# Another border between early and late row tiles, and deeper row and weight rings, in an attention and expert kernel

**Trace summary.** The page is one execution under the profiler, slowest core; times in us unless marked ns, Lnnn a source line. Parts: engine busy times, 40 slices in busy tenths (PEclk is TensorE's granted clock), DMA queues, the critical chain, the costliest instruction groups (busy, mean ns, idle before and its releaser), DMA issues.

```text
span 386.7 us, 10942 instructions
## 1 busy us (share of the span) xinstructions
PE 322.7 (83%) x3549; PEld 255.1 (66%) x3549; DVE 323.9 (84%) x1230; ACT 232.7 (60%) x574; POOL 232.7 (60%) x310
## 2 busy tenths in 40 slices
PE   3458989999999999999999998889878679899930
PEld 1336767777777776776777775656768569898920
DVE  6567789989999999999999999997899749787860
ACT  2303566675684684774865865638656458787830
POOL 4842363665685675765755856557647626666672
PEclk9999999999999999999999999999999989999975
DMA  7541261322422413422333434102555565676400
GB/s 204 144 148 43 87 193 56 117 82 92 148 59 91 131 58 93 124 59 93 118 87 103 120 90 135 37 10 72 160 147 142 141 177 166 172 192 168 132 32 6
DMA packets 34823, 42.82 MB, mean 111 GB/s; under 512 B 5481, under 2 KB 25197, under 8 KB 33232
## 3 DMA queue, kind: packets, MB, share of 16 engines
q1 hardware_dynamic: 32464, 37.77, 34.8%
q0 software_dynamic: 2304, 4.37, 3.3%
HBM read 30.65 MB, written 11.66 MB: 109 GB/s over the span
## 4 chain that ended last, share of the span: by engine, by line
PE 40%; DVE 31%; issue 11%; DMA 7%; ACT 4%; POOL 3%; SPq 2%; DVEq 0%; POOLq 0%; ACTq 0%
DVE nmf L1222 10%; PE S L910 4%; PE ST L923 4%; PE O L944 4%; PE S L905 3%; DMA out_x<-zo,x_all 3%; DVE res L1210 2%; PE MB L958 2%; PE S L903 2%; DVE x_all L1314 2%; PE S L900 2%; DMA w1s<-in_w1x 2%; PE S L1104 2%; PE O L1119 2%; PE MA L979 2%
## 5 line engine op out<-in xcount | busy, mean ns | idle before, releaser
L1222 DVE TENSOR_REDUCE nmf<-S 128x2 f32<-128x512 f32 (+1 forms) x192 | 130.4, 681 | 16.4 <-PE S L903 7.6
L683 ACT ACTIVATE p<-ST 128x1024 f32<-128x1024 f32 x64 | 65.5, 1023 | 26.3 <-PE ST L923 25.8
L501 POOL TENSOR_SCALAR_AFFINE_SELECT p<-p 128x512 f32<-128x512 f32 x64 | 41.1, 643 | 51.9 <-ACT p L687 51.2
L592 POOL DMA_INDIRECT out_x<-zo,x_all x39 | 39.3, 1007 | 31.8 <-DVE zo L1677 13.2
L497 POOL TENSOR_SCALAR_AFFINE_SELECT p<-p 128x512 f32<-128x512 f32 x64 | 40.9, 640 | 21.9 <-ACT p L683 21.5
L910 PE MATMUL S<-aug 126*128 126x128 bf16 x512 | 51.3, 224 | 0.0
L910 PEld LDWEIGHTS S<-aug 126*128 126x128 bf16 x512 | 40.9, 100 | 3.7
L905 PE MATMUL S<-causal,identb 128*128 128x256 bf16 x128 | 36.4, 284 | 7.8 <-DVE nmf L1222 7.4
L521 POOL DMA_INDIRECT xs_rows<-x_all,pos x32 | 32.7, 1021 | 15.2 <-DVE x_all L1371 9.3
L944 PE MATMUL O<-p,vaug 128*32 128x256 f32 x512 | 41.1, 390 | 0.6 <-POOL p L497 0.3
L923 PE MATMUL ST<-aug 128*128 128x256 bf16 x256 | 38.5, 272 | 1.1 <-ACT p L683 0.6
(11 more groups left out here) (185 smaller groups left out, 821.4 us busy)
## 6 DMA issues: line engine op xcount, KB each, us to landing
w1s<-in_w1x SPq DMA_DIRECT2D x39, 259.0 KB
qk_parts<-qkp SPq DMA_DIRECT2D x16, 384.0 KB
aug<-qk_parts SPq DMA_DIRECT2D x32, 192.0 KB
aug<-qk_parts SPq DMA_DIRECT2D x32, 128.0 KB
x_all<-xs_rows SPq DMA_DIRECT2D x39, 67.0 KB, 2.3
aug<-qk_parts SPq DMA_DIRECT2D x32, 64.0 KB
w_tab<-in_w2t SPq DMA_DIRECT2D x8, 256.0 KB
out_x<-zo,x_all POOLq DMA_INDIRECT x39
```

What stands on the lines that cost most here:

```text
L501: g.affine_select(out=v, in_=v, compare_op=ALU.is_ge, fill=0.0, base=0, pattern=[[0, 4], [1, P]], channel_multiplier=-1).then_inc(s["sel1" ...
L592: g.indirect_dma_start(out=out.rearrange("b t d -> (b t) d"), out_offset=bass.IndirectOffsetOnAxis(ap=xs[:, q, TOK:TOK + 1].bitcast(U32), ...
L683: a.activation(p0[:, gr % 2], ST0[:, :, :], ACT.Exp, scale=SCALE).then_inc(s["exp0"], 1)
L1222: v.tensor_reduce(dst, S[:, n % 2].rearrange("p (j n) -> p j n", j=k), op=ALU.max, axis=AX_X, negate=True).then_inc(s["red"], 1)
```

**Old kernel.**

- median of 3 runs: 388.88 us (386.77 to 390.05)
- profiled execution, its own time: 388.51 us
- its span: 386.7 us
- mean granted TensorE clock: 0.977
- PE busy: 322.7 us (83%)
- DVE busy: 323.9 us (84%)
- ACT busy: 232.7 us (60%)
- POOL busy: 232.7 us (60%)
- DMA, mean over the span: 111 GB/s

**Reference program.**

```python
def _L0_attn_ref(x, WQ, WK, WV, WO):
    Q = jnp.einsum('bsd,hkd->bhsk', x, WQ)
    K = jnp.einsum('bsd,hkd->bhsk', x, WK)
    V = jnp.einsum('bsd,hkd->bhsk', x, WV)
    scores = jnp.einsum('bhqd,bhkd->bhqk', Q, K) / math.sqrt(d_k)
    scores = jnp.where(causal, scores, -jnp.inf)
    probs = jax.nn.softmax(scores, axis=-1)
    attn = jnp.einsum('bhqk,bhkv->bhqv', probs, V)
    return jnp.einsum('bhsv,hdv->bsd', attn, WO)

def _L0_ffn_ref(input_features, centroids, ln_g, ln_b, w1, b1, w2, b2):
    x = input_features.reshape(-1, Df)
    aff = x @ centroids.T
    assign = jnp.argmax(aff, axis=1)
    order = jnp.argsort(assign)
    xs = x[order]
    es = assign[order]
    alpha = jax.nn.sigmoid(jnp.take_along_axis(aff[order], es[:, None], axis=1))
    y = jnp.zeros_like(xs)
    for e in range(nE):
        h = _layernorm(xs, ln_g[e], ln_b[e])
        h = jax.nn.relu(h @ w1[e].T + b1[e])
        ye = xs + h @ w2[e].T + b2[e]
        y = y + jnp.where((es == e)[:, None], ye, 0.0)
    out_sorted = alpha * y + (1.0 - alpha) * xs
    inv = jnp.argsort(order)
    return out_sorted[inv].reshape(Bf, Sf, Df)

x = L0_attn_x
x = x + _layernorm(_L0_attn_ref(_layernorm(x, axis=-1), ...), axis=-1)
x = x + _layernorm(_L0_ffn_ref(_layernorm(x, axis=-1), ...), axis=-1)
return x
```

**Patch.** The early tiles are cut from 12 batches: 17 early and 22 late tiles. Most of their table moves from attention steps 13 and 14 to step 15, the last. The row ring has 22 slots, the weight ring 6, the ring of output tiles 6 (it had 4), and SyncE loads six weights ahead. The pads go out two at a time at tiles 8 to 11. The last norm is applied, added to and stored by pairs of tiles, and some small operations of the last batches (`place`, `alphas`, `choose`, `power`, `scatter`, `ranks`) change places. The cut diff:

```diff
-    UB, XR, OR, WR, ZR = 3, 14, 4, 4, 4
+    UB, XR, OR, WR, ZR = 3, 22, 6, 6, 4
-    EARLY_B = 11
+    EARLY_B = 12
-    PADS_AT = 11
+    PADS_AT = 8
@@ SyncE
-            w1_next(Nth(2))
-            w1_next(Nth(3))
+            for t in range(2, WR):
+                w1_next(Nth(t))
...
-                if t in (PADS_AT, PADS_AT + 1):
-                    half = t - PADS_AT
+                if PADS_AT <= t < PADS_AT + E // 2:
                     sp.wait_ge(s["ends_d"], 1)
-                    pad(half * E // 2, (half + 1) * E // 2)
-                if t > PADS_AT + 1:
-                    if t == PADS_AT + 2:
+                    pad(2 * (t - PADS_AT), 2 * (t - PADS_AT) + 2)
+                if t + LEAD >= EARLY_T:
+                    if t + LEAD == EARLY_T:
                         sp.wait_ge(s["rt"], 1)
                         rows_scattered(scat_l, EARLY_B, B)
@@ GpSimd, attention step
+                if t.k == LAST - 1:
+                    scatter(l3, 1)
@@ GpSimd, tile step
-                if t.k == 3:
+                if t.k == 4:
+                    power(Nth(LAST), 1)
+                if t.k == 5:
                     scatter(Nth(LAST - 1), 0)
                     scatter(Nth(LAST - 1), 1)
-                if t.k == 4:
-                    power(Nth(LAST), 1)
-                if n := tile(t, -5):
-                    leave(n)
+                if (n := tile(t, -4)) and pair_of(n):
+                    for m in range(*pair_of(n)):
+                        leave(Nth(m))
...
-            scatter(Nth(LAST - 4), 1)
@@ ScalarE, tile step
-                if n := tile(t, -4):
-                    apply(n)
+                if (n := tile(t, -3)) and pair_of(n):
+                    for m in range(*pair_of(n)):
+                        apply(Nth(m))
@@ VectorE, attention step (the calls of early_table at EARLY_B + 2, 1 to 5, and EARLY_B + 3, 6 to 9, go)
+                if i.k == LAST:
+                    for n in range(1, 6):
+                        early_table(n)
                 if l2:
                     ln_stats(l2, 0)
...
                 if l2:
                     ln_variance(l2, 0)
+                if i.k == LAST:
+                    for n in range(6, 10):
+                        early_table(n)
@@ VectorE, tile step
-                if n := tile(t, -5):
-                    add_x(n)
+                if (n := tile(t, -4)) and pair_of(n):
+                    for m in range(*pair_of(n)):
+                        add_x(Nth(m))
```

More of the change, by code:

```diff
@@ L842, in _ @@
             y_out(Nth(LAST))
+            tile_step(Nth(2))
             ranks_out(Nth(LAST - 1))
-            tiles(tile_step, 2, 5)
+            tiles(tile_step, 3, 5)
             ranks_out(Nth(LAST))
@@ L1486, in step @@
                     maxima_and_stats(i, nxt, 0, 0)
-                if i.k == EARLY_B + 3:
-                    early_table(6)
                 if nxt:
                     maxima_and_stats(i, nxt, 0, 1)
-                if i.k == EARLY_B + 3:
-                    early_table(7)
+                if i.k == LAST:
+                    for n in range(1, 6):
+                        early_table(n)
                 if l2:
@@ L1496, in step @@
                     maxima_and_stats(i, nxt, 0, 2)
-                if i.k == EARLY_B + 3:
-                    early_table(8)
                 if i.k in (1, 2):
@@ L1505, in step @@
                     maxima_and_stats(i, nxt, 1, 0)
-                if i.k == EARLY_B + 3:
-                    early_table(9)
                 if l2:
                     ln_variance(l2, 0)
+                if i.k == LAST:
+                    for n in range(6, 10):
+                        early_table(n)
                 if l3:
@@ L1520, in step @@
                     maxima_and_stats(i, nxt, 1, 2)
-                if i.k == EARLY_B + 2:
-                    early_table(1)
                 if l3:
@@ L1530, in step @@
                     maxima_and_stats(i, nxt, 2, 0)
-                if i.k == EARLY_B + 2:
-                    early_table(2)
                 if l3:
@@ L1542, in step @@
                     maxima_and_stats(i, nxt, 2, 1)
-                if i.k == EARLY_B + 2:
-                    early_table(3)
                 if l3:
@@ L1551, in step @@
                     maxima_and_stats(i, nxt, 2, 2)
-                if i.k == EARLY_B + 2:
-                    early_table(4)
                 if l2:
@@ L1560, in step @@
                     maxima_and_stats(i, nxt, 3, 0)
-                if i.k == EARLY_B + 2:
-                    early_table(5)
                 if l2:
@@ L1693, in tile_step @@
                     affinities(c)
-                    place(b, 1)
                     choose(c, 0)
@@ L1723, in tile_step @@
                     scale_max(b)
-                    place(b, 0)
                 if t.k == 3:
                     choose(c, 1)
+                    place(b, 0)
+                    choose(c, 2)
+                    place(b, 1)
+                    choose(c, 3)
                     place(b, 2)
[L1728 to L1731, removed]
                     count(c, 0)
@@ L1734, in tile_step @@
                 if t.k == 4:
+                    alphas(b, 0)
                     ln_variance(c, 1)
+                    alphas(b, 1)
                 if t.k == 5:
```

**Outcome.** Change in run time: -2.6%.

The changed kernel takes 378.15 us (377.23 to 380.3, 4 runs), the kernel before 389.06 us (386.77 to 390.05, 4 runs). The ratio is 0.9736, with a 95% interval of 0.9676 to 0.9795. The profiled execution took 378.35 us; its span is 376.6 us where it was 386.7.

What follows compares the result with a forecast made beforehand. TensorE was taken to set the expert part's pace while weights are on time. Terms -6.5 (border), -1 (pace), -1 (attention) and +2 (late start) summed to -6.5 us, so 382.4; predicted 382.3 us, range 377 to 387.

Steps and rivals of the forecast that it cites:

- The direction: Whole kernel: faster by over 1% at chance 0.74, within 1% at 0.19, slower at 0.07.
- the mechanism: Expert part: row load waits for the store freeing one of 14 row slots; the weight load behind it starts late.
- the border: Between early and late tiles, 300 to 320 us: about 7.7 us lost by TensorE, 6.5 expected back.
- the pace behind it: Tiles after the border: TensorE's remaining idle time, 1.3 and 1.15 us in 20; 1 us more over the last 50 us.
- pads spread over four tiles: Border: six weight slots let SyncE run ahead through pads and late rows, now spread; no separate cost given.
- The table: Attention: table leaves two steps where VectorE is full for the last, which has a hole; worth about 1 us.
- The late start: Start of expert part: table ends near 267.5 us, first weight load goes near 268.5 instead of 266.33, 2 us late.
- The tail: End of kernel: pairing the last norm only reorders it; same seven-odd microseconds of stores.
- The other side: Border: scatters and late rows 5 us later, TensorE stalls, early weight loads crowd row loads; 391 us; slower at chance 0.07.

**Why the direction was right and the account was off.**

**The cause.** Two deeper rings make the gain: 22 row slots for 14, and six weight slots for four. The row ring is the part without which nothing is gained. SyncE issues row loads and weight loads in one order. With 14 slots a row load waits for the store of an output tile 14 tiles older, and the next w1 load stands behind it. With 14 row slots put back alone into the changed kernel it took 388.49 us, no less than the kernel before, measured beside it (386.34); with 22 row slots put alone into the kernel before it took 381.63 against 386.95. Six weight slots alone gave 386.57, nothing, and both rings together 378.65 against 386.95, ratio 0.9766, where the whole change has 0.9736. SyncE's own waits say why the two belong together: with six weight slots alone it stood 20.8 us at row loads that waited for a store, with 22 row slots alone 24.2 us at weight loads that waited for a weight slot, and with both 13.0 us at weight loads and never at a row load that waited for a store. The Trainium skill, "DMA: Bandwidth & Descriptors", in the section on the anatomy of one DMA by the GpSimd path, says that DMA engines don't wait on semaphores, and that any such wait happens on the issuing sequencer before dispatch. The traces agree: the weight load isn't slow in a queue, it isn't issued until the row load ahead of it is (312.48 us the row load, 313.98 the weight load, in the changed kernel with 14 slots).

**The direction, the range and the mechanism** held. The prediction had this chain (a row load waits for a store, and the weight load behind it starts late), and forecast 382.3 us, with 377 to 387 as the range, for a measured 378.15. The median was forecast 4 us too slow, and two terms were off by more than that with opposite signs. That the sum came so near is in part luck: the border was put 3.4 us too high and the pace behind it 4.7 us too low. Tile times below are starts of the ScalarE operation that fills `nT`, one for each of the 39 tiles, numbered from 0.

**The step that failed most: the pace behind the border.** I read TensorE's idle time, 1.3 and 1.15 us in 20, as all that was to be had, and put 1 us on it. It gave 5.7 us over tiles 14 to 38, 2.17 us a tile before and 1.93 after. Two things were wrong. The idle time alone, 2.5 us in 40, comes to 3.2 us over the 52 us of these tiles, and I took a third of it without a reason. And busy time hid more: between 320 and 340 us the groups of matmul records have means of 273 to 281 ns in both kernels, but the records overlap, and they overlapped less in the kernel that was short of weights. There 159 records made 18.66 us of busy time, 117 ns each; now 178 make 19.89, 112 ns each. At 112 ns the 159 would have been 17.8 us, so 0.9 us in 20 lay hidden, an estimate of 2.3 us over these tiles. The waits of ScalarE for w1, 15.1 us between 300 and 360 us, were in the trace before and said more than TensorE's share. The Trainium skill, "Perfetto Trace Analysis", in its summary of the profiler window per engine type, says that TensorE's window closes at an estimated end; no trace here shows the true end, and what the trace does show fits: the median w1 matmul record is 275 ns in both kernels, however the tiles are fed.

**The border** was forecast to give 6.5 us. The old stall gave more, 9.0 us between tiles 10 and 14, and a new one took 5.9 back between tiles 7 and 10, which the prediction missed: it had pads spread over four tiles as a help, at no cost. (Pads are the zero tiles written behind each expert's rows.) The first pad needs the counts of the last batch. With six weight slots SyncE comes to it, at tile 8 of its order, at 281.4 us, and VectorE makes the addresses at 290.80, not later than before (292.6); the weights of tiles 9 and 10 are issued behind it, and ScalarE waits 2.18 and 2.86 us for them. With the pads back in two bursts at tiles 11 and 12 tiles 7 to 10 took 7.38 us instead of 12.11, and tiles 10 to 14 10.71 instead of 8.37, so spreading the pads cost 2.4 us net. Net, the border gave 3.1 us (tiles 7 to 14 took 23.60 us and take 20.48), half of the forecast; with the two rings alone in the kernel before it gave 4.6 (18.96 us).

**The table.** Taking the table of the early tiles out of attention steps 13 and 14 was put at 1 us. The traces have 1.6 to 1.8: from the last store of the attention inputs to the last maximum the four kernels with the old table take 31.37 to 31.53 us, the four with the new one 29.76 each. The late start it was to cost, 2 us, was too high. I put the end of the table at 267.5 us, but VectorE makes the first rows' addresses at 265.15, since most operations fill its holes, and the first weight load goes out at 266.07 us where it went at 266.33. From the last maximum to tile 0 the new kernels need 12.1 to 12.4 us, the old ones 10.9 to 11.8: between 0.5 (the two kernels compared here) and 1.2 us is given back. Net the table brings 0.5 to 1.1 us, where I had a loss of 1. No run moved the table alone: the four kernels with the new one also have more early tiles and some small operations in other places.

**The tail** was forecast unchanged. It is 20.94 us before and 21.48 after; with the last norm and the store of each tile by itself again it is 21.94. That held within 0.5 us.

**The other side**, that late scatters and rows would stall TensorE at the border for an end at 391 us, did not come: between 300 and 360 us ScalarE waited for no rows. A stall did come at the border, by another way, the pads, and in the traces it is as large as the gain in pace (5.9 against 5.7 us).

| term | forecast | the traces |
|---|---|---|
| old stall at the border | -6.5 | -9.0 |
| new stall at the pads | none | +5.9 |
| pace behind it | -1 | -5.7 |
| attention without the table | -1 | -1.6 |
| start of the tiles | +2 | +0.5 |

The rest of the -10.1 us between the two profiled spans is in the first 230 us (-0.9, see below), in tiles 0 to 7 (+0.2) and in the tail (+0.5).

**What to carry to other kernels.**

When one queue issues two kinds of loads, look at what each of them waits for, and not only at the ring of the load that comes late: deeper weight slots were worth nothing until the row load ahead of them had a free slot, and together the two rings gave more than the sum. Before a wait is moved earlier in an in-order queue, find the time at which its condition comes true, and what stands behind it. Measure a pipelined loop by the time from one iteration to the next, not by the busy share of the engine that seems full.

**What the runs showed beyond that.**

- A wait can cost a second time, by the clock. In the changed kernel TensorE has nothing to do for 2.06 us before 301.09 us, as ScalarE waited for a weight until 300.48. The granted clock, 1.00 between 300 and 301 us, is 0.50, the lower of its two levels (1.2 and 2.4 GHz), from 302 to 305 us, and eight matmul records of w2 take 1.91 us there; at the full clock they take 1.06 (such a group at 292.53 us). From 306 us the clock is 1.00 again:

```profile
300.00:305.00 5.00, 3.91 (x21) 3.94 (x22) 2.87 (x13) 3.45 (x11) 3.14 (x5) 0.67 0.79 208
305.00:320.00 15.00, 15.00 (x136) 15.00 (x136) 13.96 (x62) 13.61 (x40) 9.98 (x11) 1.00 0.80 230
```

The w2 records of tile 9, in its timeline of TensorE:

```profile
302.62 1.91 PE L1122 MATMUL MA<-w_tab,hs 128*128 x8
```

With the pads at tiles 11 and 12, where this wait is absent, the clock stays at 1.00 from 300 to 320 us, but a dip of the same size comes earlier: 0.66 between 290 and 295 us. The kernel before has one between 315 and 320 us (0.74). The kernel before with both rings has none between 265 and 360 us, though its TensorE is busy only 3.07 us between 285 and 290. So such a dip moves with the schedule, and no run here shows what it is worth in the whole.

- In the chains that ended last a weight load of 259 KB landed after 2.05 to 2.92 us in the kernel before, and after 5.00 us in the changed kernel, when it went out at 295.45 us among pads, scatters and stores; which of them slowed it isn't shown. A store of an output tile landed after 2.2 to 5.3 us in the changed kernel, 3.4 in the median.
- The first 230 us are not equally long in each execution, though their code is the same: the store of the last attention input goes out between 229.07 and 230.59 us in the eight traces, whatever the kernel. A difference of a microsecond between two single profiles is no effect until it is placed behind such a point.
